# A two-layer graph network: el rows copied by ScalarE, chunks from a table, one padding group left out

**Profiler page.** The page is one execution under the profiler, slowest core; times in us unless marked ns, Lnnn a source line. Parts: engine busy times, 40 slices in busy tenths (PEclk is TensorE's granted clock), DMA queues, the critical chain, the costliest instruction groups (busy, mean ns, idle before and its releaser), DMA issues. The chain is left out here.

```text
span 2070.2 us, 37638 instructions
## 1 busy us (share of the span) xinstructions
PE 1740.8 (84%) x9605; PEld 1434.1 (69%) x9606; DVE 1287.5 (62%) x4809; ACT 1113.4 (54%) x3142; POOL 966.7 (47%) x1083
## 2 busy tenths in 40 slices
PE   4788887778788279999999476899999999967898
PEld 3456665666555179999999365777777777757898
DVE  7568886667677811111111597899989999974311
ACT  3366667777675223333333132677777777755543
POOL 1747777776664311111111545776777777500000
PEclk8799998998899689999999798999999999988999
DMA  5635555444440655555554533454444455400000
GB/s 161 162 93 143 134 133 131 128 130 115 115 104 14 213 195 183 186 187 181 178 178 153 120 95 101 130 149 122 127 128 127 129 130 130 105 9 6 14 21 25
DMA packets 144266, 252.64 MB, mean 122 GB/s; under 512 B 36722, under 2 KB 98984, under 8 KB 143976
## 3 DMA queue, kind: packets, MB, share of 16 engines
q0 software_dynamic: 45408, 124.48, 23.4%
q1 hardware_dynamic: 89524, 118.58, 18.7%
q10 hardware_dynamic: 9172, 7.75, 1.1%
HBM read 229.87 MB, written 20.85 MB: 121 GB/s over the span
## 5 line engine op out<-in xcount | busy, mean ns | idle before, releaser
L2593 POOL DMA_INDIRECT _and_layer_el_of_sources<-el_table,src_by_step x420 | 400.4, 953 | 174.0 <-issue 94.9
L1721 POOL DMA_INDIRECT xn_of_sources<-h_table,src_by_step x415 | 399.7, 963 | 160.9 <-issue 93.6
L2251 PE MATMUL ps<-xn_of_sources,_mix_sum_weighted_onehot 128*128 128x257 f32 x840 | 279.5, 431 | 25.1 <-DVE edge_sums L1965 20.6
L3154 PE MATMUL ps<-_and_layer_el_of_sources,ance_and_weighted_onehot 128*128 128x257 f32 x840 | 259.1, 395 | 35.4 <-DVE xn_then_edge_sums L2951 31.2
L3120 PE MATMUL ps<-combine_and_layer_er,e_and_layer_dst_onehot_T 128*128 x840 | 259.3, 393 | 21.7 <-DMA _and_layer_el_of_sources<-el_table,src_by_step 17.6
L1067 ACT ACTIVATE experts_hidden_T<-ps,experts_g_b_b 128x128 f32<-128x128 f32 x448 | 127.6, 368 | 270.3 <-PE ps L1110 270.3
L1965 DVE TENSOR_TENSOR edge_sums<-edge_sums,ps 128x257 f32 x399 | 165.1, 414 | 105.9 <-PE ps L2251 78.2
L1110 PEld LDWEIGHTS ps<-experts_xe_T,experts_expert_w 128*128 128x128 f32 x1792 | 210.2, 193 | 6.3 <-DVE experts_xe_T L1033 2.3
L1110 PE MATMUL ps<-experts_xe_T,experts_expert_w 128*128 128x128 f32 x1792 | 210.8, 276 | 2.9 <-DVE experts_xe_T L1033 2.9
L1121 PE MATMUL ps<-expert_w,experts_hidden_T 128*128 x896 | 202.8, 379 | 0.8 <-DVE experts_y_rows L1041 0.8
L3154 PEld LDWEIGHTS ps<-_and_layer_el_of_sources,ance_and_weighted_onehot 128*128 128x128 f32 x840 | 153.9, 194 | 70.8 <-DVE xn_then_edge_sums L2951 42.2
(11 more groups left out here) (464 smaller groups left out, 3145.8 us busy)
## 6 DMA issues: line engine op xcount, KB each, us to landing
experts_expert_w<-in_eW SPq DMA_DIRECT2D x56, 1024.0 KB, 5.0
score_mix_sum_rel_bcast<-rel_by_step_rows SPq DMA_DIRECT2D x84, 160.0 KB, 3.2
bine_and_layer_rel_bcast<-rel_by_step_rows SPq DMA_DIRECT2D x105, 128.0 KB, 3.1
expert_w<-in_eW SPq DMA_DIRECT2D x8, 1024.0 KB, 10.6
y_by_slot<-experts_y_rows ACTq DMA_DIRECT2D x56, 128.0 KB, 1.7
xn_of_sources<-h_table,src_by_step POOLq DMA_INDIRECT x420, 3.0
_and_layer_el_of_sources<-el_table,src_by_step POOLq DMA_INDIRECT x420, 3.0
h_table<-xn_and_x SPq DMA_DIRECT2D x5, 642.5 KB, 4.1
```

What stands on the lines that cost most here:

```text
L1721: nc.gpsimd.indirect_dma_start(got[:, g % LANES, j, :], None, S.htab_dram, bass.IndirectOffsetOnAxis(ap=S.srcX[:, g * GROUP + j:g * GROUP ...
L2251: mm(ps[:, sums_bank(m), 0:D + 1], hotw[:, g % 2, j, :], got[:, g % LANES, j, :], start=True, stop=True).then_inc(ph["sums_psum"], 1)
L2593: nc.gpsimd.indirect_dma_start(got[:, g % LANES, j, :], None, S.eltab_dram, bass.IndirectOffsetOnAxis(ap=S.srcX[:, g * FOUR + j:g * FOUR + ...
L3154: mm(ps[:, sums_bank(m), 0:D + 1], hotw[:, g % 2, j, :], got[:, g % LANES, j, :], start=True, stop=True).then_inc(ph["sums_psum"], 1)
```

**Starting point.**

| | before |
|---|---|
| median of 3 executions | 2069.75 us (2067.72 to 2073.85) |
| profiled execution | 2071.92 us, span 2070.2 us |
| mean granted clock of TensorE | 0.932 |
| TensorE busy | 1740.8 us (84%) |
| VectorE busy | 1287.5 us (62%) |
| ScalarE busy | 1113.4 us (54%) |
| GpSimd busy | 966.7 us (47%) |

**Task.**

```python
# layer 0
h = x @ Wv + bv; q = h @ wq + bq; k = h @ wk + bk
e = q[src] + k[dst]
c = where(e > 0, e, 0.2 * e)
attn = softmax of c over the edges of one dst
out = segment_sum(h[src] * attn[:, None], dst)
# layer 1 (feat is the layer-normed x)
el = feat @ W_src + b_src
er = feat @ W_dst + b_dst
score = leaky_relu(el[src] + er[dst], 0.2) @ attn
a = softmax of score over the edges of one dst
out = segment_sum(el[src] * a[:, None], dst)
# then: linear attention of the nodes added, layer norm, router, experts
```

**Change tried.** In the front, ScalarE copies the el rows out of PSUM, without the bias; the bias goes into er's bias, as a scalar into the scores, and is added back (times the softmax sum) in `ffn_layer1`. The eps of the root becomes the bias of ScalarE's Sqrt. In both passes the last group, which is padding alone, is left out of gathers, scores and sums; chunk sizes come from a table that ends in 3, 2, 2 groups (layer 0) or 4, 3, 2 (layer 1) and has 22 chunks instead of 21. The diff, cut to its core:

```diff
 # ffn_layer1, VectorE
             def add_sums(n):
                 g = norms[n]
                 for t in g:
+                    own(v.scalar_tensor_tensor(S.acc[:, t, 0:D], S.el_bias[:, 0:D], S.acc[:, t, D:D + 1],
+                                               S.acc[:, t, 0:D], ALU.mult, ALU.add))
+                own.wait()
+                for t in g:
                     own(v.scalar_tensor_tensor(S.X[:, t, :], S.acc[:, t, 0:D], inv[:, t:t + 1], S.X[:, t, :],
                                                ALU.mult, ALU.add))
...
 # score_mix_sum_layer0
-    CHUNKS = GROUPS // CHUNK
+    USED = GROUPS - 1
+    sizes = [CHUNK] * 19 + [3, 2, 2]
+    CHUNKS = len(sizes)
+    firsts = [sum(sizes[:c]) for c in range(CHUNKS + 1)]
...
-    SLOTS0 = GROUPS + SUM
+    SLOTS0 = USED + SUM
...
-        cols = lambda c: slice(c * STEPS_C, (c + 1) * STEPS_C)
-        group_ok = lambda g: 0 <= g < GROUPS
-        ends_chunk = lambda s: s % CHUNK == CHUNK - 1 and 0 <= s < GROUPS
+        cols = lambda c: slice(firsts[c] * GROUP, firsts[c + 1] * GROUP)
+        rows_of = lambda c: sizes[c] * GROUP
+        chunk_of = [c for c in range(CHUNKS) for _ in range(sizes[c])]
+        place = [g - firsts[chunk_of[g]] for g in range(USED)]
+        ended = [firsts[c + 1] - 1 for c in range(CHUNKS)]
+        group_ok = lambda g: 0 <= g < USED
+        ends_chunk = lambda s: s in ended
...
-            for g in range(S.gathered_early, GROUPS):
+            for g in range(S.gathered_early, USED):
...
             def chain_a(c):
-                R = STEPS_C
+                R = rows_of(c)
...
                 if c:
-                    own(v.tensor_copy(carry[0:1, 0, 0:1], carry[0:1, 0, R:R + 1]))
+                    last = rows_of(c - 1)
+                    own(v.tensor_copy(carry[0:1, 0, 0:1], carry[0:1, 0, last:last + 1]))
+                    if R < last:
+                        own(v.memset(carry[0:1, 1, R - 1:R], -BIG))
...
 # combine_score_mix_sum_layer1 (the same edits as above, and:)
-    GROUPS4 = STEPS // FOUR
+    USED = STEPS // FOUR - 1
     STEPS_C = CHUNK * FOUR
-    CHUNKS = GROUPS4 // CHUNK
+    sizes = [CHUNK] * 19 + [4, 3, 2]
+    CHUNKS = len(sizes)
...
-        rows = lanes_flat[:, 6 * LANE:6 * LANE + D + 1]
+        rows = S.el_bias
+        small = ph.sb("eps_of_norm", [P, 1])
...
+        cuts_at = [ended[0] - 1] + [max(ended[c] - 1, ended[c - 1] + 2) for c in range(1, CHUNKS)]
...
             def root(t):
                 if t is None:
                     return
-                act.wait_ge(ph["eps_done"], t + 1)
-                a.activation(rstd[:, t:t + 1], rstd[:, t:t + 1], ACT.Sqrt).then_inc(ph["sqrt_done"], 1)
+                if t == 0:
+                    act.wait_ge(ph["eps_made"], 1)
+                act.wait_ge(ph["moments_done"], t + 1)
+                a.activation(rstd[:, t:t + 1], mv[:, t, 1:2], ACT.Sqrt, bias=small[:, 0:1]).then_inc(ph["sqrt_done"], 1)
+
+            def el_row(t):
+                if t is None:
+                    return
+                k = t // RING
+                if k >= 2 and t % RING == 0:
+                    act.wait_ge(ph[f"el_out{k % 2}"], 16 * (k // 2))
+                act.wait_ge(ph["el_psum"], t + 1)
+                a.activation(el[:, k % 2, t % RING, :], ps[:, t % 2, 0:D + 1], ACT.Copy).then_inc(ph["el_done"], 1)
...
             for u in range(FRONT):
+                el_row(front(u - 3))
                 copy_T(front(u - 2))
                 normalise(front(u - 1))
...
-            def eps(t):
-                if t is None:
-                    return
-                dve.wait_ge(ph["moments_done"], t + 1)
-                v.tensor_scalar_add(rstd[:, t:t + 1], mv[:, t, 1:2], 1e-5).then_inc(ph["eps_done"], 1)
-
-            def el_row(t):
-                if t is None:
-                    return
-                k = t // RING
-                if k >= 2 and t % RING == 0:
-                    dve.wait_ge(ph[f"el_out{k % 2}"], 16 * (k // 2))
-                dve.wait_ge(ph["el_psum"], t + 1)
-                v.tensor_tensor(el[:, k % 2, t % RING, :], ps[:, t % 2, 0:D + 1], rows[:, :], ALU.add
-                                ).then_inc(ph["el_done"], 1)
...
-                    own(v.tensor_tensor(y, y, got[:, h:h + n, :, D], ALU.add))
+                    own(v.scalar_tensor_tensor(y, y, rows[:, D:D + 1], got[:, h:h + n, :, D], ALU.add, ALU.add))
...
-                el_row(front(u - 3))
                 if u == 1:
...
+                    own(v.tensor_tensor(bd[:, :], bd[:, :], rows[:, 0:D], ALU.add))
...
-                eps(front(u))
```

More of the change, by code:

```diff
@@ L1637, in parts @@
         def parts(c):
-            g, h = c * CHUNK, c * CHUNK % LANES
-            n = min(CHUNK, LANES - h)
-            return [(g, h, n), (g + n, 0, CHUNK - n)][:1 if n == CHUNK else 2]
+            g, h = firsts[c], firsts[c] % LANES
+            n = min(sizes[c], LANES - h)
+            return [(g, h, n), (g + n, 0, sizes[c] - n)][:1 if n == sizes[c] else 2]
         begins = [MLP + 5 * t // 2 for t in range(NODE_TILES)]
@@ L1696, in _ @@
                              ).then_inc(ph["row_keys_in"], 16)
-            for g in range(3, GROUPS):
-                if g % CHUNK == 3:
-                    chunk_keys(g // CHUNK)
+            for g in range(3, USED):
+                if g in ended:
+                    chunk_keys(ended.index(g))
                 rel_rows(g)
@@ L1928, in weights @@
                 dve.wait_ge(ph["weight_psum"], c + 1)
-                w = ps[:, 5, P:P + STEPS_C]
+                R = rows_of(c)
+                w = ps[:, 5, P:P + R]
                 if c >= 2:
-                    dve.wait_ge(ph["hotw_by_act"], CHUNK * (c - 1))
-                v.tensor_scalar(minus[:, c % 2, :], w, -1.0, None, ALU.mult)
-                v.scalar_tensor_tensor(rescale[:, c % 2:c % 2 + 1], ps[:, 5, P + STEPS_C:P + STEPS_C + 1],
+                    dve.wait_ge(ph["hotw_by_act"], firsts[c - 1])
+                v.tensor_scalar(minus[:, c % 2, 0:R], w, -1.0, None, ALU.mult)
+                v.scalar_tensor_tensor(rescale[:, c % 2:c % 2 + 1], ps[:, 5, P + R:P + R + 1],
                                        first[:, 0, c:c + 1], first[:, 1, c:c + 1], ALU.mult, ALU.add)
@@ L1959, in add @@
                 new = ps[:, sums_bank(m):sums_bank(m) + 1, 0:D + 1]
-                if m % STEPS_C == 0:
-                    c = g // CHUNK
+                if j == 0 and place[g] == 0:
+                    c = chunk_of[g]
                     dve.wait_ge(ph["weights_ready"], c + 1)
@@ L2173, in _ @@
                 if ends_chunk(s):
-                    scores(s // CHUNK)
+                    scores(ended.index(s))
                 weigh(s - WEIGH)
@@ L2197, in _ @@
                     own.wait()
-                if s % CHUNK == 2 and s < GROUPS:
-                    cuts(s // CHUNK)
+                if ends_chunk(s + 1):
+                    cuts(ended.index(s + 1))
                 if ends_chunk(s - 1):
-                    weights(s // CHUNK - 1)
-            dve.wait_ge(ph["added"], STEPS)
+                    weights(ended.index(s - 1))
+            dve.wait_ge(ph["added"], GROUP * USED)
             dve.wait_ge(ph["old_psum"], NODE_TILES)
@@ L2216, in dst_keys @@
                 if g >= CHUNK:
-                    pe.wait_ge(ph["k_summed"], g // CHUNK)
-                at = 3 * GROUP * (g % CHUNK)
+                    pe.wait_ge(ph["k_summed"], chunk_of[g])
+                at = 3 * GROUP * place[g]
                 for j in range(GROUP):
@@ L2392, in mix_b @@
                 old_logits(row_of(u, 4, finals), u // 2)
-            mm(ps[:, 5, 0:CHUNKS], S.ones[0:1, :], S.relX[0:1, ::STEPS_C], start=True, stop=True
-               ).then_inc(ph["firsts_psum"], 1)
+            same = sum(n == CHUNK for n in sizes)
+            mm(ps[:, 5, 0:same], S.ones[0:1, :], S.relX[0:1, 0:same * STEPS_C:STEPS_C], start=True, stop=True)
+            for c in range(same, CHUNKS):
+                k = firsts[c] * GROUP
+                ins = mm(ps[:, 5, c:c + 1], S.ones[0:1, :], S.relX[0:1, k:k + 1], start=True, stop=True)
+            ins.then_inc(ph["firsts_psum"], 1)
             pe.wait_ge(ph["zeros_made"], 1)
@@ L2502, in parts @@
         def parts(c):
-            g, h = c * CHUNK, c * CHUNK % LANES
-            n = min(CHUNK, LANES - h)
-            return [(g, h, n), (g + n, 0, CHUNK - n)][:1 if n == CHUNK else 2]
+            g, h = firsts[c], firsts[c] % LANES
+            n = min(sizes[c], LANES - h)
+            return [(g, h, n), (g + n, 0, sizes[c] - n)][:1 if n == sizes[c] else 2]
         col = lambda g: slice(g * FOUR, (g + 1) * FOUR)
-        cols = lambda c: slice(c * STEPS_C, (c + 1) * STEPS_C)
-        group_ok = lambda g: 0 <= g < GROUPS4
-        ends_chunk = lambda s: s % CHUNK == CHUNK - 1 and 0 <= s < GROUPS4
+        cols = lambda c: slice(firsts[c] * FOUR, firsts[c + 1] * FOUR)
+        rows_of = lambda c: sizes[c] * FOUR
+        chunk_of = [c for c in range(CHUNKS) for _ in range(sizes[c])]
```

(84 more changed lines are left out.)

92 lines of the change are left out of this document (50 added, 42 removed).

**Predicted.** VectorE was taken to pace the layer 1 front and pass, with a ScalarE-TensorE ring limiting the front's gain. -8 + 0.8 + 0.5 + 1.5 = -5.2 us gave 2064.5 us, set to 2063.5 for removed gathers; range 2056 to 2070 us.

**Effect.** The edit hardly moved the run time (-0.4%).

The changed kernel took 2063.8 us (median of 7 runs, 2057.88 to 2069.37) against 2069.75 us for the kernel before (median of 7, 2066.68 to 2075.56). The ratio is 0.996 with a 95% interval of 0.9943 to 0.9977, so it is faster by 0.2 to 0.6%, or 4.8 to 11.8 us. The profiled executions have spans of 2070.2 and 2060.1 us.

The account below looks back on a forecast made before the run.

Parts of the forecast that it names:

- The microsecond that the removed gathers were to hand back: Both passes: gathers of the left-out group may return another microsecond, taking the sum from 2064.5 to 2063.5 us.
- The front's term: Layer 1 front, 25 tiles: dropping VectorE's el and eps additions gives 8 us of up to 13 us.
- the ring: Layer 1 front: a cycle through ScalarE and TensorE, 2.67 us from copy to copy, keeps a third or more.
- net of +0.8 us: Layer 1 pass: one slot less (4.11 us) and one chunk more (about 4.9 us) cost +0.8 us.
- +0.5 us: Layer 0 pass: one slot less and one chunk more, same balance as layer 1, taken as +0.5 us.
- The bias added back: Final layer: 25 additions return the bias; only those before the first tiles are exposed, +1.5 us.

**Why the prediction was right, and which term was mis-sized.**

**The cause of the gain is the front of layer 1.** The front is the stage of 25 node tiles ahead of the layer 1 pass. VectorE paced it (61.8 us busy in 64 us of its rounds), and the change took two operations per tile off VectorE: the el addition, now a copy by ScalarE, and the eps addition, now a bias of ScalarE's root. With the front's part of the change alone the kernel took 2063.83 us, the same as with the whole change (2063.8 us). With the passes' part alone (a padding group less and a chunk more in each layer) it took 2070.21 us, the same as before (0.9993, interval 0.9977 to 1.0009). The front shrank from 92.14 to 86.84 us. The stretch behind it, up to the fourth one-hot of the pass, went from 18.13 to 17.25 us, since the el rows reach their table earlier: the last write to it was issued 2.3 us ahead of the pass's first one-hot before the change (1251.83 against 1254.11 us) and 3.4 us ahead after it (1244.77 against 1248.17 us). That is 6.2 us together, of which the bias added back in the last stage takes 1.45 us. The net of 4.7 us stands against a measured difference of the medians of 6.0 us, with an interval of 4.8 to 11.8 us.

**The total was right, in part by luck.** The forecast was 2063.5 us, faster by 0.3%, with a range of 2056 to 2070 us; measured were 2063.8 us and a ratio of 0.996. Its terms do not add up to that as measured. The front gave 5.3 us and not 8. The microsecond that the removed gathers were to hand back is shown by no run: with the passes' part alone the time stayed as before. The 0.9 us behind the front were in no term, and layer 0 went 0.7 us down instead of 0.5 us up, within its scatter. With the measured terms (-6.2 us for the front and the stretch behind it, +1.45 for the bias, +0.8 and -0.7 for the passes of layers 1 and 0) the sum would be 2065.1 us; the measured median lies 1.3 us lower, inside its interval.

**The front's term was mis-sized.** The prediction gave the front 8 us out of a possible 13: 25 tiles times 0.34 us for the el addition and 0.2 us for eps. It was 5.3 us. The prediction named what would hold the rest: a ring of ScalarE's copy of the transposed row, the el matmuls, the er matmuls and the next transposes, which turns in 2.69 us. But it held the ring to keep a third; the ring and VectorE's other waits kept more than half. Before the change 10 of the 24 distances between copies were 2.67 to 2.70 us, after it 16. Three more are 4.2 us, where the sums over the heads' statistics (20 matmuls) stand in the ring as well. By stretches: in the first six tiles, where VectorE had had slack and the ring already set the distance, nothing was saved (16.38 before, 16.83 us after); in the next 18 rounds 5.7 us (63.53 to 57.82) of a possible 9.7; behind the last tile nothing (12.23 and 12.19 us). In the 18 rounds VectorE gave up 8.3 us of work and was idle 2.3 us more. The trace of before showed the floor: five of the first six distances were 2.69 us.

**The ring is shown, and it is not the whole of the missing part.** With the er matmuls issued behind the next transposes, one swap in TensorE's order, the copies came 1.87 to 1.95 us apart in 8 of the 24 distances, and the front fell by another 2.4 us to 84.41 us, where three kernels without the swap had 86.73 to 88.12 us. Only 1.1 us of this lie in the 18 rounds. What stays missing there lies partly in VectorE's wait for the root, 3.3 us up to the end of the front after the change against 1.2 us before; in the 18 rounds alone it was 2.9 us after the change and still 2.5 us with the swap. ScalarE runs its queue in order. Ahead of the root now stands the el copy, which waits for its matmuls (2.05 us at 1206.04 us), and in some rounds, as before, a square of 1.25 us. One such round after the change, in which VectorE waited 0.82 us:

```profile
1208.11 1.25 ACT L2637 ACTIVATE ance_and_weighted_onehot<-heads_then_weights 128x1280 f32<-128x1280 f32 x1
...
1209.27 0.28 ACT L2690 ACTIVATE _and_layer_el_of_sources<-_and_layer_el_of_sources,ne_and_layer_eps_of_norm 128x1 f32<-128x1 f32 x1
...
1209.58 0.16 DVE L2757 RECIPROCAL _and_layer_el_of_sources<-_and_layer_el_of_sources 128x1 f32<-128x1 f32 x1 [0.82 <-ACT _and_layer_el_of_sources L2690]
```

That these 2.1 us would come back with another order on ScalarE was not tried. By the Trainium skill, "PSUM — Partial Sum Buffer", section "Engine vs sequencer instructions", matmuls start and complete in program order and the queues of ScalarE and VectorE are strict first in, first out; the swap agrees with that for TensorE.

**A group less was paid for by a chunk more, as forecast.** The softmax works by chunks of groups. In layer 1 VectorE took 4.11 us for the slot of one group and about 4.9 us more for a chunk. The tail of the layer, from the scores of the 19th chunk to the next stage, took 72.79 us with the padding group left out and only 21 chunks; with the 22nd chunk it took 77.44, 78.22 and 77.63 us in three kernels, so the chunk costs 4.7 to 5.4 us. With the group kept and 21 chunks it took 76.73 and 77.26 us, so the group is worth 3.9 to 4.5 us. The prediction's net of +0.8 us holds (77.8 mean against 77.0), with one profile behind each of these tails. A short chunk costs nearly as much as a full one, since the scans take no less time for fewer rows: 462 ns for a scan of 8 rows and 460 ns for one of 20.

**In layer 0 the balance is not settled.** The prediction took +0.5 us. The tail took 71.49 and 71.44 us with the group and 21 chunks, and 69.75, 71.52 and 71.04 us without it and with 22: a mean change of -0.7 us within a scatter of 2 us. With 21 chunks and no group it took 69.48 us, so the cost of a chunk is not shown there.

**The bias added back cost what was forecast.** The prediction put 1.5 us on the extra additions at the start of the last experts. From the first operation of that stage to the second pair of transposes it is 5.80 us before (1844.44 to 1850.24) and 7.25 us after (1833.14 to 1840.39), 1.45 us more. The same stretch took 7.24 or 7.25 us in the three other kernels with the bias added back, and 5.81 us with the passes' part alone. That the later additions cost nothing is argued: VectorE is busy for 77 us of the 210 us behind 1844 us after the change. The whole of the last stage cannot show it, as it scatters by 5 us (225.7 and 220.6 us without the additions, 224.5 to 226.9 us with them). The first of these additions, for one tile and then for two, and the transposes of TensorE:

```profile
1833.71 0.48 DVE L1397 SCALAR_TENSOR_TENSOR xn_then_edge_sums<-el_bias_and_dot,xn_then_edge_sums 128x256 f32<-128x256 f32 x1
...
1836.38 0.87 DVE L1397 SCALAR_TENSOR_TENSOR xn_then_edge_sums<-el_bias_and_dot,xn_then_edge_sums 128x256 f32<-128x256 f32 x2
```

```profile
1840.39 0.69 PE L1211 MATMUL ps<-ident,xn_and_x 128*128 128x128 f32 x2 [3.18 <-DVE xn_and_x L1418]
```

**What the touched stretches leave open.** The profile of before spends 473.7 us between the scores of the 1st and the 19th chunk of layer 1, that of after 468.5 us, though the order of the work there is the same and the edits touch there only one scalar in the scores. The difference goes with the clock that TensorE was granted. One chunk of before took 28.2 us at a mean clock of 0.88, where its neighbours took 25.8 and 25.3 us at 1.00; with the passes' part alone one took 31.1 us at 0.89. VectorE's busy time hardly moved (23.50 and 23.90 us in the two chunks shown, columns as above):

```profile
1508.27:1534.03 25.76, 23.51 (x104) 18.77 (x104) 23.50 (x94) 19.50 (x53) 19.66 (x21) 1.00 0.50 133
1534.03:1562.20 28.17, 25.81 (x103) 21.13 (x104) 23.90 (x93) 19.45 (x53) 18.98 (x22) 0.88 0.46 119
```

The whole stretch before, with the passes' part alone, after, and with the front's part alone:

```profile
1294.00:1767.71 473.71, 436.52 (x1957) 355.03 (x1958) 432.21 (x1693) 346.26 (x909) 346.76 (x366) 0.98 0.51 130
```

```profile
1296.79:1770.47 473.68, 438.94 (x1958) 357.16 (x1958) 432.12 (x1693) 346.22 (x909) 347.62 (x366) 0.97 0.51 130
```

```profile
1287.23:1755.70 468.47, 431.64 (x1958) 350.83 (x1958) 431.60 (x1693) 345.93 (x909) 347.38 (x366) 0.99 0.52 132
```

```profile
1290.24:1760.31 470.07, 433.83 (x1958) 353.85 (x1957) 432.80 (x1693) 345.98 (x909) 347.43 (x366) 0.99 0.51 131
```

All four kernels with the front's part took 468.5 to 470.1 us here, at 0.99 to 1.00, and both without it 473.7 us, at 0.97 and 0.98. With one profile of each this may be chance, or the front's part may change how often the clock falls later in the pass; no run tells these apart. If it is an effect, a part of the gain lies here, and in no term of the prediction. So the difference of the two spans (10.1 us) is not a measure of the change; the medians, and the stretches that the edits touch, are.

**What to carry to other kernels.**

When work is moved off the engine that paces a loop, look in the trace for the next cycle that closes across engines: the shortest distance that keeps coming back between two equal instructions (here 2.69 us, in 10 of 24 rounds already) is the floor, and rounds at the floor give nothing. Work in fixed batches whose cost hardly depends on their length (a chunk of layer 1 at 4.7 to 5.4 us, long or short) should be cut into as few batches as possible: the same removal of a group with 21 chunks instead of 22 shortened the tail of layer 1 by 4.7 us and gave a ratio of 0.993 instead of 0.996, though the intervals of the two overlap. Judge a change of some microseconds by the stretches that it touches and by runs with one part alone, not by the difference of two spans, and compare the granted clock of a stretch before its time.

**What the runs showed of the hardware.**

The root of 128x1 took 198 ns with its eps added ahead by VectorE, and 289 ns with eps as a bias tile, 91 ns more for the operand. By the Trainium skill, "ScalarE: Activation LUTs", section "What ACT_TABLE_LOAD costs", each such one-per-partition operand adds about 93 ns to an ACTIVATE; the trace agrees. The mean of one, before (1178 to 1242 us) and after (1178 to 1236 us):

```profile
L2657 ACT ACTIVATE _and_layer_el_of_sources<-_and_layer_el_of_sources 128x1 f32<-128x1 f32 x19 | 3.8, 198 | 8.3 <-DVE _and_layer_el_of_sources L2739 8.3
```

```profile
L2690 ACT ACTIVATE _and_layer_el_of_sources<-_and_layer_el_of_sources,ne_and_layer_eps_of_norm 128x1 f32<-128x1 f32 x19 | 5.5, 289 | 1.5 <-DVE _and_layer_el_of_sources L2776 1.2
```

The same row of 128x257 out of PSUM took 380 ns as ScalarE's copy and 420 ns as VectorE's addition. And a single indirect gather from the el table, usually 0.94 to 0.96 us on GpSimd, took 2.04 us once in the kernel before and 2.06 us once in the kernel with the swap, of 420 in the pass of layer 1. With the swap it was the second of the pass, and the fourth one-hot came 1.6 us later than after the change.
